# Four weight matrices loaded by casting transfers from GpSimd's queue, in an attention and feed-forward kernel

### What does this kernel compute?

```python
def _reference_tuple_inner(x, ln_g, ln_b, Wx, Ww, bw, Wk, Wv, Wr, Wo):
    xn = (x - mu) / jnp.sqrt(var + EPS) * ln_g + ln_b
    w = jax.nn.sigmoid(xn @ Wx @ Ww + bw).reshape(Bb, Tt, nh, hs)
    k = (xn @ Wk).reshape(Bb, Tt, nh, hs)
    v = (xn @ Wv).reshape(Bb, Tt, nh, hs)
    r = jax.nn.sigmoid(xn @ Wr).reshape(Bb, Tt, nh, hs)
    def step(state, inp):
        kt, vt, wt, rt = inp
        state = (1.0 - wt)[..., None] * state + kt[..., None] * vt[..., None, :]
        out = jnp.einsum('bhd,bhde->bhe', rt, state)
        return (state, out)
    ...
    y = jnp.moveaxis(outs, 0, 1).reshape(Bb, Tt, C) @ Wo

def _L0_ffn_ref(x, ...):      # H 1024, F 4096, int32 weights with scales
    w1 = _dequant(fc1_q, fc1_scales, G)
    y = jax.nn.silu(hf @ w1 + fc1_bias)
    w2 = _dequant(fc2_q, fc2_scales, G)
    return residual + 0.5 * (y @ w2 + fc2_bias)

x = x + _layernorm(_L0_attn_ref(_layernorm(x), ...))
x = x + _layernorm(_L0_ffn_ref(_layernorm(x), ...))
```

### What was edited?

The six staged tiles wsp, the 32 loads on SyncE's queue and the 32 casts on GpSimd go. In their place GpSimd issues eight transfers, two for each matrix, that read f32 from HBM and write bf16 into the weight tile, 4 rows of 1024 elements in each of 128 partitions. Wk is issued after 12 of VectorE's 16 casts, Wr after the normalization of chunk 2, Wv after the last M product, Wo after the normalization of chunk 4. TensorE waits on the transfers' own semaphores. SyncE's other loads keep their order, and the first loads of xr and dqi no longer wait for casts.

```diff
--- before.py
+++ after.py
@@ -189,14 +189,10 @@
     xn2f = [sb(f"xn2f{i}", [128, D], BF16) for i in range(2)]
 
 
-    NRD, NRP = 6, 6
+    NRD, NRP = 6, 4
     at[0] = ebase
     wsd = [sb(f"wsd{i}", [128, D], F32) for i in range(NRD)]
     assert at[0] <= eend
-    at[0] = qbase
-    wsp = [sb(f"wsp{i}", [128, D], F32) for i in range(3)]
-    at[0] = rbase
-    wsp += [sb(f"wsp{i + 3}", [128, D], F32) for i in range(3)]
     bwf = zs[0][0:1, :]
 
 
@@ -238,7 +234,7 @@
     d_const, d_bw, d_scl = sem("d_const"), sem("d_bw"), sem("d_scl")
     d_wd = [sem(f"d_wd{i}") for i in range(NRD)]
     d_wp = [sem(f"d_wp{i}") for i in range(NRP)]
-    s_init, s_bw, s_cd, s_cp = sem("s_init"), sem("s_bw"), sem("s_cd"), sem("s_cp")
+    s_init, s_bw, s_cd = sem("s_init"), sem("s_bw"), sem("s_cd")
     s_Mmm, s_Mev = sem("s_Mmm"), sem("s_Mev")
 
     d_x = [sem("d_x0"), sem("d_x1")]
@@ -305,27 +301,16 @@
                         in_=src[128 * (n // 2):128 * (n // 2 + 1), :]).then_inc(d_wd[n % NRD], 16)
         x_load(2)
         x_load(3)
-        for n in range(32):
-            if n >= NRP:
-                e.wait_ge(s_cp, n - NRP + 1)
-            src = (Wk, Wr, Wv, Wo)[n // 8]
-            e.dma_start(out=wsp[n % NRP][:, :],
-                        in_=src[128 * (n % 8):128 * (n % 8 + 1), :]).then_inc(d_wp[n % NRP], 16)
-            if n == 10:
-                x_load(4)
-            if n == 18:
-                x_load(5)
-            if n == 23:
-                e.wait_ge(d_scl, 32)
-                e.dma_start(out=sc1[:, :], in_=s1b_d.unsqueeze(1).broadcast_to(
-                    [8, 16, 4096])).then_inc(d_sc, 16)
-                e.dma_start(out=sc2[:, :], in_=s2b_d.unsqueeze(1).broadcast_to(
-                    [32, 4, D])).then_inc(d_sc, 16)
+        x_load(4)
+        x_load(5)
+        e.wait_ge(d_scl, 32)
+        e.dma_start(out=sc1[:, :], in_=s1b_d.unsqueeze(1).broadcast_to(
+            [8, 16, 4096])).then_inc(d_sc, 16)
+        e.dma_start(out=sc2[:, :], in_=s2b_d.unsqueeze(1).broadcast_to(
+            [32, 4, D])).then_inc(d_sc, 16)
         for s in range(NCH):
             if s + 6 < NCH:
                 x_load(s + 6)
-            if s == 0:
-                e.wait_ge(s_cp, 32)
             if s >= 3:
                 e.wait_ge(d_u[s % 3], 16 * (s // 3))
             e.dma_start(out=xr[s % 3][:, :],
@@ -499,7 +484,7 @@
             c, h = idx // 2, idx % 2
             e.wait_ge(s_y, 2 * c + 2)
             if idx == 0:
-                e.wait_ge(s_cp, 32)
+                e.wait_ge(d_wp[3], 32)
             for k in range(KSL):
                 ins = e.matmul(bank, yfm[c % 2][:, 128 * k:128 * (k + 1)],
                                wO[:, D * k + 512 * h:D * k + 512 * (h + 1)], start=(k == 0),
@@ -511,7 +496,7 @@
             if kd == "Z" and idx == 0:
                 e.wait_ge(s_bw, 2)
             if kd == "V" and idx == 0:
-                e.wait_ge(s_cp, 24)
+                e.wait_ge(d_wp[2], 32)
             xs = xn_fm[(c // 2) % 3]
             t0 = 128 * (c % 2)
             for k in range(KSL):
@@ -526,7 +511,7 @@
             w = wK if kd == "K" else wR
             e.wait_ge(s_xnf, 2 * p + 2)
             if idx == 0:
-                e.wait_ge(s_cp, 8 if kd == "K" else 16)
+                e.wait_ge(d_wp[0 if kd == "K" else 1], 32)
             for q in range(2):
                 f0 = 128 * (2 * m + q)
                 for k in range(KSL):
@@ -1091,19 +1076,28 @@
         e.dma_start(out=s1b_d, in_=s1).then_inc(d_scl, 16)
         e.dma_start(out=s2b_d, in_=s2).then_inc(d_scl, 16)
         e.wait_ge(s_init, 3)
-        for c in range(3):
+        for c in range(2):
             gpsimd_xn(e, c)
-        for n in range(32):
-            dst = (wK, wR, wV, wO)[n // 8]
-            k = n % 8
-            if n == 6:
+
+        def w_load(i, h):
+            dst, src = (wK, wR, wV, wO)[i], (Wk, Wr, Wv, Wo)[i]
+            e.dma_start(out=dst[:, 4 * D * h:4 * D * (h + 1)].rearrange("q (k f) -> q k f", f=D),
+                        in_=src[512 * h:512 * (h + 1), :].rearrange(
+                            "(k q) f -> q k f", q=128)).then_inc(d_wp[i], 16)
+
+        e.wait_ge(s_cd, 12)
+        for w in range(3):
+            if w == 1:
+                gpsimd_xn(e, 2)
+            for h in range(2):
+                if w == 2 and h == 0:
+                    e.wait_ge(s_Mmm, 16)
+                w_load(w, h)
+            if w == 1:
                 gpsimd_xn(e, 3)
-            if n == 16:
-                e.wait_ge(s_Mmm, 16)
-                gpsimd_xn(e, 4)
-            e.wait_ge(d_wp[n % NRP], 16 * (n // NRP + 1))
-            e.tensor_copy(out=dst[:, D * k:D * (k + 1)],
-                          in_=wsp[n % NRP][:, :]).then_inc(s_cp, 1)
+        gpsimd_xn(e, 4)
+        for h in range(2):
+            w_load(3, h)
         for s in range(NCH):
             if 0 < s and s + 4 < NCH:
                 gpsimd_xn(e, s + 4)
```

### What does the profiler show before the change?

How to read it: one execution, slowest core, us unless ns; L and a number is a source line. 1 busy time by engine, 2 the same in 40 slices (tenths; PEclk the granted TensorE clock), 3 DMA queues, 4 the chain that set the end, 5 groups by cost and what they waited for, 6 DMA issues and landing times.

```text
span 979.5 us, 18387 instructions; the slowest of 8 cores (972.8 to 979.5 us)
## 1 busy us (share of the span) xinstructions
PE 888.2 (91%) x6280; PEld 470.6 (48%) x6280; DVE 435.5 (44%) x852; ACT 381.7 (39%) x609; POOL 270.1 (28%) x309
## 2 busy tenths in 40 slices
PE   2788299999999999999968999999999999999996
PEld 1256145666566555556534444444444444444442
DVE  5330376777777787766665343210132003310122
ACT  0236146575756656665732430134112430133111
POOL 2263432333333333322220004420042102420041
PEclk9999679999999999999977999999999999999998
DMA  8999733545554444437967991230021301210011
GB/s 225 326 312 235 266 128 125 173 153 157 167 169 153 151 157 150 149 109 245 266 232 247 307 294 48 86 87 1 1 87 43 86 1 43 86 43 1 1 65 43
DMA packets 56390, 137.60 MB, mean 140 GB/s; under 512 B 21962, under 2 KB 22090, under 8 KB 55148
## 3 DMA queue, kind: packets, MB, share of 16 engines
q1 hardware_dynamic: 56236, 136.29, 44.1%
q0 software_dynamic: 64, 0.13, 0.1%
HBM read 102.98 MB, written 33.69 MB: 140 GB/s over the span
## 4 chain that ended last, share of the span: by engine, by line
PE 62%; DVE 17%; DMA 9%; issue 5%; ACT 3%; POOL 1%; SPq 1%; DVEq 1%; ACTq 0%; POOLq 0%
PE pb L698 23%; PE up L679 15%; PE op L679 7%; PE pb L504 6%; PE pb L533 6%; DMA wsp<-Wo 3%; DVE xn_fm L763 3%; DVE ktil L793 2%; DVE bn L843 2%; DVE xr L838 2%; DVE pev L803 2%; DMA wsp<-Wk 2%; DMA wsp<-Wr 1%; PE up L560 1%; DMA wsp<-Wv 1%
## 5 line engine op out<-in xcount | busy, mean ns | idle before, releaser
L698 PE MATMUL pb<-fw,fh 128*128 128x512 bf16 x1024 | 221.7, 379 | 0.0
L679 PE MATMUL up<-fxn,fw 128*128 128x512 bf16 x688 | 157.7, 383 | 2.0 <-DVE fxn L922 2.0
L698 PEld LDWEIGHTS pb<-fw,fh 128*128 128x128 bf16 x1024 | 100.2, 98 | 120.8
L935 DVE SCALAR_TENSOR_TENSOR ft<-pb,ft 128x512 f32<-128x512 f32 x32 | 22.1, 691 | 242.3 <-PE pb L698 242.3
L679 PEld LDWEIGHTS up<-fxn,fw 128*128 128x128 bf16 x688 | 67.7, 98 | 84.5 <-issue 5.0
L1071 ACT ACTIVATE fh<-up,b1col 128x512 bf16<-128x512 f32 x86 | 59.1, 688 | 102.0 <-PE up L679 102.0
L1085 ACT ACTIVATE fo<-ft,rs 128x1024 f32<-128x1024 f32 x16 | 19.9, 1241 | 181.9 <-POOL rs L1198 181.9
L679 PE MATMUL op<-fxn,fw 128*128 128x512 bf16 x336 | 79.4, 379 | 0.0
L1014 ACT ACTIVATE Eb<-up 128x454 bf16<-128x454 f32 x128 | 63.1, 548 | 35.1 <-PE up L545 35.1
L1188 POOL TENSOR_SCALAR rs<-mv 128x1 f32<-128x1 f32 x16 | 4.1, 255 | 247.2 <-DVE mv L945 247.2
L533 PE MATMUL pb<-xn_fm,wR 128*128 128x256 bf16 x512 | 62.3, 277 | 0.0
(11 more groups left out here) (104 smaller groups left out, 1175.9 us busy)
## 6 DMA issues: line engine op xcount, KB each, us to landing
dqi<-q SPq DMA_DIRECT2D x58, 512.0 KB, 5.4
w_d<-dqw SPq DMA_DIRECT2D x48, 256.0 KB, 2.7
xb<-x SPq DMA_DIRECT2D x16, 512.0 KB, 3.9
xr<-x SPq DMA_DIRECT2D x16, 512.0 KB, 4.7
u_d<-xr SPq DMA_DIRECT2D x16, 512.0 KB, 6.0
fw<-w_d SPq DMA_DIRECT2D x4, 2048.0 KB, 11.6
fu<-u_d SPq DMA_DIRECT2D x16, 512.0 KB, 4.3
out<-fo SPq DMA_DIRECT2D x16, 512.0 KB, 2.9
```

Source lines behind the costliest of these rows:

```text
L679: ins = e.matmul(f1b[N % 3], fw1[:, c0:c0 + 128], fx[:, 512 * k:512 * (k + 1)], start=(k == 0), stop=(k == KSL - 1), skip_group_check=True)
L698: ins = e.matmul(pb[i % 4], fh[:, 512 * k + 128 * j:512 * k + 128 * (j + 1)], fw2[:, D * k + 512 * hf:D * k + 512 * (hf + 1)], start=(k == ...
L935: e.scalar_tensor_tensor(out=tl, in0=pb[i % 4], scalar=0.5, op0=ALU.mult, in1=tl, op1=ALU.add).then_inc(s_t, 1)
```

### How fast was the old version?

| | |
|---|---|
| time, median of 3 runs | 980.9 us (980.45 to 982.78) |
| the profiled execution's own time | 981.05 us |
| its span (slowest core, core 0) | 979.5 us |
| spans of the eight cores | 972.8 to 979.5 us |
| PE busy | 888.2 us (91%) |
| DVE, ACT, POOL busy | 435.5, 381.7, 270.1 us |
| DMA queue q1 (issued by SyncE) | 136.29 MB, 44.1% of 16 engines |
| DMA queue q0 (issued by GpSimd) | 0.13 MB, 0.1% |

### What was predicted before the run?

The first 110 us were taken as bound in turn by transfers, TensorE and, at slot 0's end, the weight queue; 980.9 - 10.2 - 1.4 - 1.0 + 1.5 = 969.8 us, range 963 to 984 in 8 cases of 10.

### What happened to the run time?

Run time stayed within half a per cent, down by 0.37%.

The changed kernel takes 978.0 us (median), against 980.7 us before. The ratio of the two, 0.9963 with an interval of 0.9950 to 0.9976, leaves disturbed runs out; it is 3.6 us of 981. The kernel is faster, but by a third of the 11 us that were forecast.

What follows compares the result with a forecast made beforehand.

Steps and rivals of the forecast that it cites:

- The gain that was booked at the end of slot 0: End of slot 0: VectorE's idle before its first dequantization goes, minus 10.2 us; ktil products without GpSimd's casts, minus 1.4 us.
- The wait ahead of the first dequantization goes, minus 10.2 us.: End of slot 0: q1's loads wait only for early x tiles, land before 107.6 us, and VectorE's 10.24 us idle goes.
- At the rate of before everything arrives in time.: Weights in slot 0: Wv's transfers start at about 62 us, wanted at 97.2; 4.2 MB have 35 us, 120 GB/s.
- Early contention delays the M product, plus 1.5 us.: Start: first weight transfers run beside the last staged Ww and WxT tiles, delaying them and the M product, plus 1.5 us.
- GpSimd's casts no longer slow VectorE, minus 1.4 us.: End of slot 0: four ktil products took 2.43 us during casts against 1.03 without; another 1.4 us off.
- A shorter idle ahead of the products with pev gives clock back behind them, minus 1 us.: Behind the stall TensorE runs 5.42 us of work at clock 0.50; shorter idle gives back 1 us, at most 2.7.
- The rival, casting at less than half the rate.: Casting transfers at say 150 GB/s: Wv lands near 118 us, TensorE stands about 21 us, time about 991 us; slower 0.20.

### Why was the prediction wrong in size?

The forecast was 969.8 us, 11 us faster; measured were 978.0 us, 0.9963 of the time before (0.9950 to 0.9976), about 3.6 us faster. The sign was right, and the time lies inside the range of 963 to 984 us.

The gain that was booked at the end of slot 0 came. More than half of it was lost again in three other places (us; slowest cores are core 0 before and core 4 after, medians are over the eight cores of the two profiled executions):

| stretch | booked | slowest cores | medians |
|---|---|---|---|
| from the start to slot 0's first product | +1.5 | +6.8 | +4.3 |
| from there to VectorE's second four ktil products | 0 | +1.4 | +1.9 |
| from there to the first product with pev | -11.6 | -12.6 | -10.4 |
| from there to the end | -1.0 | +0.6 | +1.4 |
| the whole span | -11.1 | -3.8 | -3.1 |

The first loss is a hold-up of GpSimd at an issue, and a lower clock of TensorE behind it; in the second V waits for Wv on six cores; with the third goes a lower clock again.

**Main cause.** The change takes no work from what bounds the first 110 us: the transfer engines. The four matrices took 55 us of all 16 engines on the slowest cores both as plain loads and as casting transfers (50 and 54 us by medians), and from 30 to 98 us the engines' share is 1.00 before and 1.03 after (core 0). When the integers for the first dequantization move ahead, other loads land later. The runs moved the wait around: with more descriptor space for GpSimd's transfers the first V block waited 4.3 to 9.7 us for Wv on all cores (980.4 us); with 2.5 MB of SyncE's loads then held until Wv had landed, that wait was nil and VectorE waited 2.1 to 6.1 us for the integers (975.5 us); with Wo then issued last, the first O block waited 2.8 to 14.4 us (983.0 us). With Wo's 4.2 MB left out altogether (the O blocks then multiply by the matrix that still lies in the tile), all these waits were gone and the time was 971.9 us, 0.9899 of the time before (0.9875 to 0.9924). Of the kernels that were run, only the one with fewer bytes came near what the prediction had for the same bytes in another order.

Point by point:

- *The wait ahead of the first dequantization goes, minus 10.2 us.* It went, on all cores, where it had been 6.5 to 10.8 us, and the stretch that holds it shortened as booked. But the early integers were not worth 10.2 us to the kernel: with them again held back until Wo had landed, VectorE waited 2.2 to 4.5 us on four cores, V waited for Wv on none, and the kernel took 0.9973 of the time before, against 0.9963, a difference that is not clear of the noise. The sum booked the end of one wait and not what the loads ahead of it would do to the others.
- *"At the rate of before everything arrives in time."* This is the step that failed. It gave Wv 35 us and set 120 GB/s against 334. But the engines were full already (a share of 0.99 at 334 GB/s stood in the row that the prediction used), and in these 35 us they had also to move the rest of Wr, the scales, x and xr, the integers and part of Wo. Nor could all of Wv start at 62 us: its first half left at 63.9 to 67.5 us, and its second half only at 72.6 to 80.8 us, held at the issue by GpSimd. The changed kernel makes V wait 1.1 to 2.9 us for Wv on six of its eight cores, where the sum had nothing.
- *Early contention delays the M product, plus 1.5 us.* This term was mis-sized, at +4.3 us (medians), and its reason did not show: TensorE reached the gap in the M product at 56.7 us before and 55.9 us after (medians). What was missing here was GpSimd. It issues the transfers in the order of its program, and with 2048 bytes for descriptors it stood 9.5 to 11.7 us at the second half of Wr. The statistics of chunk 3 were ready at 56.1 us, its normalization could begin only at 59.5 us (slowest core), TensorE's gap ahead of its transposes grew from 1.7 us to 4.1 to 5.5 us, and matmuls behind the gap ran at a granted 1.2 GHz, which added 1.4 to 3.8 us up to the first block that needs Wr. Slot 0 began at 95.6 us in place of 91.3 (medians). With that normalization put ahead of both halves of Wr the gap was back at 1.7 us and the kernel took 975.3 us, 0.9940 of the time before: 2.3 us of the 7.5 us that are missing.
- *GpSimd's casts no longer slow VectorE, minus 1.4 us.* Right, and more, on the slowest cores: four ktil products took 1.04 us in place of 2.43, rtil 0.42 us in place of 1.25, together 2.2 us.
- *A shorter idle ahead of the products with pev gives clock back behind them, minus 1 us.* The sign was wrong. A granted 0.50 was seen again in part of the stretch from 110 to 130 us, and now also behind the new gap, from 65 to 70 us on the slowest core, at the price given above. Behind slot 0's first product with pev the kernel took 1.4 us longer (medians), with a granted clock of 0.96 in place of 1.00 from 20 to 60 us behind it on most cores. What lowered it there was not found.
- *The rival, casting at less than half the rate.* It did not come: 307 GB/s of bytes read against 303 on the slowest cores.

On the hold-up the Trainium skill says, in "DMA: Bandwidth & Descriptors", section "SWDGE vs HWDGE vs iDMA", that for such transfers GpSimd itself writes the descriptors into rings in a reserved part of SBUF. The runs agree: with 3072 bytes in place of 2048 the two halves of Wr left together. How many descriptors the space lets in flight was not settled; at 2048 bytes the issue times fit two transfers in flight.

Another rule of the Trainium skill, in "SBUF — State Buffer", section "SBUF: two separate sides", would have given the hold-up to VectorE, whose two-port copies keep GpSimd from writing descriptors. The trace does not agree for this hold-up: GpSimd stood from 48.1 to 58.8 us (slowest core), while VectorE was idle until 52.2 us and again from 56.1 us on, together 6.8 of these 10.7 us.

The Trainium skill's page "DMA: Bandwidth & Descriptors", section "Queues, rings and completion order", says that each transfer engine takes turns, packet by packet, between the queues that have work. That fits Wv landing about 9 us earlier on core 0 when 2.5 MB of SyncE's queue were held back; no run shows the turns themselves.

Left open: whether some order of the same bytes does better than 975.3 us was not searched. No run separates the transfer engines from the memory behind them as what sets the rate of about 305 GB/s. That the hold-up at the issue is the same shortage, descriptor space that comes free only as transfers end, is argued and not shown. No run isolates what the clock cost.

### What carries over to other kernels?

The end of a wait for a load shortens a kernel by its length only if the other loads are not made late by it, and for that the transfer engines need room. Where their share is near 1 for the whole stretch, add up the bytes that must land before each deadline, for all queues together, before booking the end of one wait as a gain; here less traffic gave 0.9899, and orders of the same bytes gave 0.9935 to 1.0017. Transfers issued by an engine that also computes can hold it up at the issue, so what others wait for goes ahead of them: that alone was worth about 2 us. An idle time that a change puts into TensorE's work can also cost behind its end: here the granted clock fell to 0.50, and 1.4 to 3.8 us went with it.

### What did the runs show of the hardware that was not expected?

- Transfers that cast f32 to bf16 ran at 307 GB/s of bytes read, near the plain loads (303 GB/s on the slowest cores, 332 by medians over the cores); the profile counts their bytes by what they write (8.4 MB for 16.8 MB read).
- GpSimd can stand at the issue of a transfer for long, 9.5 to 11.7 us at the second half of Wr and up to 25.8 us at that of Wo, and the profile names no releaser that explains it (mostly "issue").
- Removing such a hold-up with more descriptor space made the kernel slower (0.9987 against 0.9963): the integers' loads then left at 65 to 69 us in place of 77 to 85, beside Wv, and V waited 4.3 to 9.7 us.
